# Two tiles of a second projection made among the logits, the first projection done in groups, and the unit diagonal added by GpSimd

### What is the reference?

```python
h = jnp.maximum(_layernorm(x, axis=-1), 0.0)
# L0, STEPS = 2, P_TOP = 0.9; S is adj, X is h
S = S + jnp.eye(n)
R = S / jnp.clip(S.sum(axis=1, keepdims=True), 1e-12)
Xf, Xa = X, X
for s in range(2):
    A = adj_from_feats(Xa)      # softmax of (Xa W1 W2) (Xa W3)^T, kept up to the top 0.9 of the mass of each row
    Xf = R @ Xf
    Xa = A @ Xa
    Z = Z + (Xf @ U1[s] + Xa @ U2[s])
Y = X + Z
x = x + layernorm(Y) * gamma + beta
# L1
h = jnp.maximum(_layernorm(x, axis=-1), 0.0)
B = (adj + adj.T) * 0.5 + jnp.eye(n)
d = where(B.sum(1) > 0, B.sum(1) ** -0.5, 0)
out = x + adj @ (d[:, None] * B * d[None, :]) @ h
```

### What does the change do?

- The unit diagonal of R is added by GpSimd to each loaded row tile of `adj` (a block of 128 x 128), ahead of ScalarE's row sum and of TensorE's transposition. The two identity matmuls in each product with R, in both stages that have them, go. The stored panels now hold the diagonal, so in the last product (where it isn't wanted) GpSimd takes y1's two parts away from the `x` tile in two operations.
- The projection to queries and keys works on groups of two tiles (the last of three): 24 matmuls of 256 or 384 columns for a group, in place of 24 of 128 columns for each tile. The transposed tiles lie in XB for it.
- Two V tiles are made among the second logits, a quarter (six matmuls) after each of eight logits tiles, in the ACC banks. The other nine follow the logits, in BIG.
- The two last V tiles do both first halves, then both second halves, so that U2's first half is given up earlier; the first panel of RG is loaded then, and the second after the last V tile. U2's second half is loaded into X before the logits, its first half split ahead of the last projection.
- The steps of VectorE that read V (nine) and RG (seven in the search) get a new list of places among the 49 evaluations; the last flags are joined after the last RG tile.

```diff
-        v_after = [1 + 8 * i // 5 for i in range(NT)]
+        IN_LOGITS = 2
+        V_AFTER = dict(zip(range(IN_LOGITS, NT), (3, 6, 8, 10, 12, 14, 16, 19, 21)))
+        RG_AFTER = dict(enumerate((25, 29, 32, 36, 39, 43, 46)))
+        def v_bank(i, j):
+            return ACC[j][0:rows(i), :] if i < IN_LOGITS else BIG[i % 2][0:rows(i), j * D:(j + 1) * D]
...
+                if i == NT - 3:
+                    sp.wait_ge(weights_made, NT)
+                    for a in range(2):
+                        sp.dma_start(raw_u2_1()[:, a, :].rearrange("p (k d) -> p k d", d=D),
+                                     u2_1[a * (D // 2):(a + 1) * (D // 2), :].rearrange("(k p) d -> p k d", p=P)
+                                     ).then_inc(u2_loaded, 16)
...
+                if i == NT - 2:
+                    load_panel(0, xa_u_made, NT)
...
-            for i in range(2):
-                load_panel(i, v_made, NT)
-                load_part(i)
+            load_part(0)
+            load_panel(1, v_made, NT)
+            load_part(1)
...
+            for i in range(NT):
+                pool.wait_ge(adj_loaded[i % 2], 16 * uses(i))
+                R = rows(i)
+                d = ar(i)[:, i * P:i * P + R]
+                nc.gpsimd.tensor_tensor(d, d, ident[0:R, 0:R], ALU.add).then_inc(ones_added, 1)
...
+            for i in range(NT):
+                if i == 0:
+                    pool.wait_ge(y1_low, NT)
+                pool.wait_ge(x1_loaded[i % 2], 16 * uses(i))
+                x = stg(i % 2, i)
+                link(nc.gpsimd.tensor_tensor(x, x, nat(XB, 0, i).bitcast(F32), ALU.subtract))
+                nc.gpsimd.tensor_tensor(x, x, nat(XB, 1, i).bitcast(F32), ALU.subtract).then_inc(x1_less, 1)
...
             for i in range(NT):
                 row_max(1, i)
-                if i in (1, 7):
-                    u2_low_part(i // 7)
-            evals = (NT - ACT_TILES) * (HALVINGS[1] + len(AIMS[1]))
-            rg2_after = [v_after[-1] + 8 + 5 * i for i in range(NT)]
+                if i == 1:
+                    u2_low_part(1)
+                if i == 5:
+                    part_step(0)
+                if i == 7:
+                    v_low_part(0)
+                if i == 9:
+                    part_step(1)
+            v_low_part(1)
             def between1(n):
-                if n in v_after:
-                    v_step(v_after.index(n))
-                if n in rg2_after:
-                    rg2_step(rg2_after.index(n))
+                for i, after in V_AFTER.items():
+                    if n == after:
+                        part_step(i)
+                        v_low_part(i)
+                for i, after in RG_AFTER.items():
+                    if n == after:
+                        rg2_step(i)
             search(1, between1)
-            early = len([i for i in range(NT) if rg2_after[i] < evals])
-            for i in range(early, 6):
-                rg2_step(i)
+            rg2_step(7)
             choose(1, 0)
-            rg2_step(6)
-            rg2_step(7)
+            rg2_step(8)
             choose(1, 1)
-            rg2_step(8)
+            rg2_step(9)
...
             for i in range(NT):
                 dve.wait_ge(last_made, i + 1)
-                dve.wait_ge(x1_loaded[i % 2], 16 * uses(i))
+                dve.wait_ge(x1_less, i + 1)
...
-            def project(i, n):
-                pe.wait_ge(t_high, n + 1)
-                pe.wait_ge(t_low, n + 1)
-                c = rows(i)
-                for which in range(2):
+            def project(q):
+                pe.wait_ge(t_high, 2 * NT + GROUPS[q][-1] + 1)
+                pe.wait_ge(t_low, 2 * NT + GROUPS[q][-1] + 1)
+                c = group_columns(q)
+                for which, out_ in ((0, ACC[1][:, 0:c]), (1, keys_bank(q))):
                     m = 0
                     for wh, th in PASSES:
                         for k in range(KB):
-                            last = nc.tensor.matmul(ACC[1][:, which * P:which * P + c], wqk(which, wh, k),
-                                                    tr(n % 2, th, k)[:, 0:c], start=(m == 0),
+                            last = nc.tensor.matmul(out_, wqk(which, wh, k), xt_group(q, th, k), start=(m == 0),
                                                     stop=(m == 3 * KB - 1))
...
-                graph_product(i, i % 2, XA, ACC[0], also=ident_r).then_inc(product_made, 1)
+                graph_product(i, i % 2, XA, ACC[0]).then_inc(product_made, 1)
...
-                if i >= 1:
-                    project(i - 1, 2 * NT + i - 1)
+                if i >= 2 and i % 2 == 0 and i // 2 <= NG - 1:
+                    project(i // 2 - 1)
...
+            def times_u2(i, j, first=0, count=3 * KB):
+                R = rows(i)
+                steps = [(th, uh, k) for th, uh in PASSES for k in range(KB)]
+                for m in range(first, first + count):
+                    th, uh, k = steps[m]
+                    last = nc.tensor.matmul(v_bank(i, j), tr(i % 2, th, k)[:, 0:R], u2(j, uh, k), start=(m == 0),
+                                            stop=(m == 3 * KB - 1))
+                if first + count == 3 * KB:
+                    last.then_inc(v_made if j else xa_u_made, 1)
...
             for i in range(NT):
                 logits(1, i)
+                if 2 <= i < 2 + 4 * IN_LOGITS:
+                    t, quarter = (i - 2) // 4, (i - 2) % 4
...
+                    times_u2(t, quarter // 2, quarter % 2 * 6, 6)
...
+            for i in range(IN_LOGITS, NT - 2):
+                v_free(i)
+                times_u2(i, 0)
+                times_u2(i, 1)
+            for i in (NT - 2, NT - 1):
+                v_free(i)
+                times_u2(i, 0)
+            for i in (NT - 2, NT - 1):
+                times_u2(i, 1)
...
-                graph_product(i, i % 2, XA, ACC[(i + 1) % 2], also=ident_r).then_inc(rg_made, 1)
-                if i == 7:
+                graph_product(i, i % 2, XA, ACC[(i + 1) % 2]).then_inc(rg_made, 1)
+                if i == NT - 2:
                     join_flags(NT)
-                if i == 9:
-                    join_flags(NT + 1)
+            join_flags(NT + 1)
```

More of the change, by code:

```diff
@@ L207, in tr, with group, group_columns, xt @@
             return TR[:, o:o + D] if k is None else TR[:, o + k * P:o + (k + 1) * P]
+        GROUPS = [(i, i + 1) for i in range(0, NT - 3, 2)] + [(NT - 3, NT - 2, NT - 1)]
+        NG = len(GROUPS)
+        def group(i):
+            return min(i // 2, NG - 1)
+        def group_columns(q):
+            return sum(rows(i) for i in GROUPS[q])
+        def xt(i, half):
+            o = (group(i) % 2) * 24 * P + half * 12 * P
+            t = GROUPS[group(i)].index(i)
+            return XB[:, o:o + 12 * P].rearrange("p (k c) -> p k c", k=KB)[:, :, t * P:(t + 1) * P]
+        def xt_both(i):
+            o = (group(i) % 2) * 24 * P
+            t = GROUPS[group(i)].index(i)
+            return XB[:, o:o + 24 * P].rearrange("p (k c) -> p k c", c=3 * P)[:, :, t * P:(t + 1) * P]
+        def xt_group(q, half, k):
+            o = (q % 2) * 24 * P + half * 12 * P + k * 3 * P
+            return XB[:, o:o + group_columns(q)]
+        def keys_bank(q):
+            c = group_columns(q)
+            return ACC[1][:, 2 * P:2 * P + c] if c <= 2 * P else ACC[0][:, 0:c]
         def ar(i):
@@ L259, in gnn_kernel @@
         x1_loaded = [sem(f"x1_loaded{k}") for k in range(2)]
+        ones_added = sem("ones_added")
+        x1_less = sem("x1_less")
         ht_stored = [sem(f"ht_stored{k}") for k in range(2)]
-        tr_stored = [sem(f"tr_stored{k}") for k in range(2)]
+        xt_stored = [sem(f"xt_stored{k}") for k in range(2)]
         h_stored = sem("h_stored")
@@ L311, in gnn_kernel @@
         flags_joined = sem("flags_joined")
+        xa_u_made = sem("xa_u_made")
         v_made = sem("v_made")
@@ L351, in total, with xt_stores, qk_count, raw_u2_1 @@
             return (NT - slot + 1) // 2
[L353 to L359, removed]
+        def xt_stores(q):
+            return sum(len(GROUPS[k]) for k in range(q % 2, q + 1, 2))
+        def qk_count(q):
+            return NB + q + 1
         def bank(n):
             return n % 2 if n < NT else 1
[L365 to L370, removed]
-        u1_first_tile = (NT * D) // N
-        v_after = [1 + 8 * i // 5 for i in range(NT)]
+        u1_first_tile = (NT * D) // N
+        IN_LOGITS = 2
[3 more added lines that the diff above has]
+            return ACC[j][0:rows(i), :] if i < IN_LOGITS else BIG[i % 2][0:rows(i), j * D:(j + 1) * D]
+        def raw_u2_1():
+            return X[:, 0:2 * (N + 8)].rearrange("p (a c) -> p a c", a=2)[:, :, 0:HALF // 2]
+        def halves(t):
+            return t.rearrange("p (a c) -> p a c", a=2)
         block = ctx.enter_context(nc.Block())
@@ L483, in _, with load_panel @@
             load_h(1)
[L484 to L487, removed]
             load_g()
+            def load_panel(i, free, count):
```

(97 more changed lines are left out.)

117 lines of the change are left out of this document (60 added, 57 removed).

### What does the profiler show before the change?

How to read it: one execution, slowest core, us unless ns; L and a number is a source line. 1 busy time by engine, 2 the same in 40 slices (tenths; PEclk the granted TensorE clock), 3 DMA queues, 4 the chain that set the end, 5 groups by cost and what they waited for, 6 DMA issues and landing times.

```text
span 1021.7 us, 10772 instructions
## 1 busy us (share of the span) xinstructions
PE 862.8 (84%) x3923; PEld 688.9 (67%) x3923; DVE 654.3 (64%) x1194; ACT 352.1 (34%) x543; POOL 111.2 (11%) x156
## 2 busy tenths in 40 slices
PE   2767999998679999976995989987776868999997
PEld 2645888786457888764873867665565657877785
DVE  6566888888787875145668899689897224440100
ACT  4654322312112212143647680145354543331000
POOL 2300000000000000000000000036455640000000
PEclk9976999999879989966997999987878979999999
DMA  8904546443011111154564556301114143525674
GB/s 286 289 17 167 189 189 250 152 185 140 21 55 42 42 42 42 42 188 153 174 188 176 210 203 231 105 21 61 35 62 151 53 126 112 161 87 201 232 255 153
DMA packets 63786, 140.08 MB, mean 137 GB/s; under 512 B 6496, under 2 KB 31300, under 8 KB 59492
## 3 DMA queue, kind: packets, MB, share of 16 engines
q1 hardware_dynamic: 63716, 139.26, 39.5%
HBM read 92.43 MB, written 46.80 MB: 136 GB/s over the span
## 4 chain that ended last, share of the span: by engine, by line
PE 44%; DVE 31%; DMA 9%; ACT 8%; issue 4%; POOL 2%; SPq 1%; DVEq 1%; ACTq 0%; POOLq 0%
PE ACC L1592 22%; PE BIG L1707 5%; DVE X L1174 5%; DMA out_dram<-STG 4%; DVE cand L1248 4%; DVE X L1256 4%; PE ACC L1505 3%; PE ACC L1610 3%; DMA PAN<-panels_d 3%; ACT X L865 3%; PE BIG L1572 2%; PE BIG L1560 2%; DVE X L1270 2%; DVE state L1092 2%; PE BIG L1523 2%
## 5 line engine op out<-in xcount | busy, mean ns | idle before, releaser
L1592 PE MATMUL ACC<-XA,PAN 128*128 128x512 f32 (+3 forms) x1452 | 356.3, 405 | 13.7 <-issue 13.7
L1592 PEld LDWEIGHTS ACC<-XA,PAN 128*128 128x128 f32 (+3 forms) x1452 | 276.8, 192 | 82.0 <-issue 16.1
L1174 DVE SCALAR_TENSOR_TENSOR X<-E,state 128x1354 bf16<-128x1354 f32 (+1 forms) x104 | 163.9, 1624 | 0.2
L1592 PE MATMUL ACC<-XB,PAN 128*128 128x512 f32 (+3 forms) x363 | 83.9, 391 | 1.8 <-DMA PAN<-panels_d 1.7
L865 ACT ACTIVATE X<-E,state 128x1354 bf16<-128x1354 f32 (+1 forms) x56 | 79.1, 1414 | 14.7 <-DVE state L1228 14.7
L1592 PEld LDWEIGHTS ACC<-XB,PAN 128*128 128x128 f32 (+3 forms) x363 | 66.4, 184 | 19.1 <-DMA PAN<-panels_d 3.5
L638 POOL TENSOR_SCALAR pairs<-pairs 128x2 f32<-128x2 f32 x12 | 3.9, 322 | 624.3 <-DVE STG L1400 619.1
L1572 PE MATMUL BIG<-ident_r,E 128*128 128x128 f32 (+3 forms) x363 | 48.9, 288 | 25.2 <-DVE E L1316 23.4
L804 ACT ACTIVATE STG<-ACC,state 128x512 f32<-128x512 f32 (+1 forms) x22 | 15.1, 688 | 159.5 <-issue 96.4
L1760 PE MATMUL ACC<-XB,PAN 128*128 128x512 f32 (+3 forms) x242 | 69.2, 450 | 0.0
L790 ACT CAST PAN<-BIG 128x1408 fp32r<-128x1408 f32 x33 | 43.8, 1329 | 73.0 <-PE BIG L1572 73.0
(11 more groups left out here) (189 smaller groups left out, 1105.0 us busy)
## 6 DMA issues: line engine op xcount, KB each, us to landing
PAN<-panels_d SPq DMA_DIRECT2D x22, 1408.0 KB, 6.3
panels_d<-PAN SPq DMA_DIRECT2D x11, 1408.0 KB, 5.7
AR<-in_adj_dram SPq DMA_DIRECT2D x10, 677.0 KB, 7.8
E<-in_adj_dram SPq DMA_DIRECT2D x10, 677.0 KB
E<-in_adj_dram SPq DMA_DIRECT2D x10, 640.0 KB
ht_d<-XB SPq DMA_DIRECT2D x22, 256.0 KB, 3.6
XB<-ht_d SPq DMA_DIRECT2D x11, 512.0 KB, 4.7
xat_d<-TR SPq DMA_DIRECT2D x11, 512.0 KB, 2.6
```

The source lines that it names most:

```text
L1174: nc.vector.scalar_tensor_tensor(out=scratch(len(evaluated))[0:R, :], in0=Et(i), scalar=t_try[0:R, i:i + 1], in1=Et(i), op0=ALU.is_gt, op1 ...
L1592: last = nc.tensor.matmul(acc[0:R, :], pan(slot, ph)[0:c, k * P:k * P + R], nat(rhs, rh, k), start=(m == 0), stop=(m == n - 1))
```

### How fast was the old version?

| what | value |
|---|---|
| median of 3 runs | 1026.09 us |
| lowest, highest | 1019.58, 1027.26 us |
| profiled execution, its time | 1023.83 us |
| profiled execution, span of the trace | 1021.7 us |
| mean granted TensorE clock | 0.915 |
| TensorE matmul busy | 862.8 us (84%) |
| VectorE busy | 654.3 us (64%) |
| ScalarE busy | 352.1 us (34%) |
| GpSimd busy | 111.2 us (11%) |
| chain that ended last | TensorE 44%, VectorE 31%, DMA 9%, ScalarE 8% |

### What was predicted before the run?

After the second logits, TensorE was taken to hold up VectorE first and panel loads to hold up TensorE later. The terms 26 + 10 + 3 - 3 = 36 us gave 990 us, range 968 to 1012 us.

### Faster or slower?

New time over old: 0.9757, so faster.

| what | before | changed |
|---|---|---|
| median | 1025.97 us (4 runs, 1019.58 to 1027.26) | 999.68 us (4 runs, 996.44 to 1002.25) |
| ratio to the kernel before | 1 | 0.9757, 95% interval 0.972 to 0.9795 |
| profiled execution, time and span | 1023.83, 1021.7 us | 996.44, 994.7 us |

The change is faster by 2.4%, about 26 us. The median lies inside the range of the prediction and 10 us above its likeliest value. The profiled execution of the changed kernel is its fastest run, so the traces differ by 27.0 us.

What follows compares the result with a forecast made beforehand.

Steps and rivals of the forecast that it cites:

- 26 us for the stretch from the end of the second logits to the end of RG: Second logits' end to RG's end: RG ending some 23 us sooner, plus most of VectorE's V wait removed, counted as 26 us.
- the 23 us that the forecast had counted for RG by itself: RG's end some 23 us sooner: 12.7 us from two V tiles, about 5 us panel load, 5 us identity pairs.
- the load of the first panel, hidden behind the last half tiles, as 5 us gained: Before RG: loading its first panel during the last half tiles should hide about 5 us of 8.93 us.
- VectorE's wait of 19.4 us for V tiles: Second search: the new places remove most of VectorE's 19.4 us idle time and let RG run closer to the search.
- 10 us from the grouped projection: Choosing stage: 120 projection matmuls of 264 stay, TensorE saves some 16 us, VectorE's choosing needs nearly that period; 10 us counted.
- 3 us in the first R products: First R products: they lose eleven identity pairs, counted as 3 us gained.
- 5 us in RG: RG: identity pairs cost about 0.5 us for each tile, so dropping them gains 5 us.
- 3 us lost at the end: Between a tile's load and last addition: two GpSimd operations of 1.28 us each, store queued ahead, counted as 3 us lost.
- The logits stay about even: Second logits: idle TensorE time takes the eight quarters of V tiles, so no gain or loss was counted.

### Why was the prediction right, and why it was 10 us too low?

The forecast was 990 us, 36 us faster; the change gave 999.68 us, 26 us faster (ratio 0.9757, interval 0.972 to 0.9795). Two causes of the gain are shown. Two of the eleven V tiles were made in TensorE's idle time among the second logits: with all eleven after the logits again the kernel took 1011.14 us, about 10 us more than the changed kernel, part of it by waits of that run's own list of places (6.04 us ahead of the last V tile). And the projection was done in groups: the kernel before with the grouping alone took 1016.83 us against 1023.03 us, about 7 us less. Together that is at most 17 of the 26 us. What the new places of VectorE's steps and the earlier split of U2 are worth by themselves was not tried, so the rest isn't assigned. The main cause of the missing 10 us is one load in the DMA queue: with RG's second panel loaded ahead of the last partial sum's store the changed kernel took 991.52 us (ratio 0.9684, interval 0.9642 to 0.9727), about 8 us less.

- **26 us for the stretch from the end of the second logits to the end of RG.** This is the term that was mis-sized. RG ended 21.8 us sooner after the logits (152.7 us against 174.5 us), close to the 23 us that the forecast had counted for RG by itself. But at VectorE's fourth selection (its choosing of the kept entries for the fourth row tile), where the two kernels run alike again, only 16.7 us were left (169.9 us after the logits against 186.6 us). The term had three flaws.
  - It took the load of the first panel, hidden behind the last half tiles, as 5 us gained. The first panel's load did come forward, and RG's first tile began 1 us after V's end. But RG's second tile needs the second panel, and that load stood in the queue behind a store that waited for VectorE; it left 12.3 us after its place was free (519.8 to 532.1 us), and TensorE idled 9.73 us. With the last two V tiles made whole and both panels loaded after them, the kernel took 999.28 us (ratio 0.9746): this part of the change bought nothing until the second load was moved.
  - It let VectorE's wait of 19.4 us for V tiles go. That wait fell to 0.5 us, but VectorE then waited 8.0 us for copies of V tiles, 5.5 us of it at the last tile but one, whose second half now comes after the first half of the last tile, and 9.5 us at RG steps. VectorE's idle time in the search (length less busy time) fell only from 28.3 to 22.5 us.

```profile
DVE XB L1238 <- ACT XB L923: 8.0, 5, 5.5
```

  - It counted RG's end as the end of the stretch. Before, the weights of the first tile were ready when RG ended, and the next product started its transposition at once. After, RG was no longer last there: TensorE waited 2.03 us for VectorE's weights, and the 22 matmuls behind that took 7.40 us in place of 5.20 us, at a mean granted clock of 0.68 in place of 1.00. The end of RG, the transposition and these matmuls in the changed kernel, and the same 22 matmuls before:

```profile
608.17 7.90 PE L1672 MATMUL ACC<-XA,PAN 128*74 128x512 f32 x33
618.23 1.42 PE L1656 MATMUL BIG<-ident_r,E 128*128 128x128 f32 x11 [2.03 <-DVE E L1400]
622.41 7.40 PE L1873 MATMUL ACC<-XB,PAN 128*128 128x512 f32 x22
...
654.33 5.20 PE L1760 MATMUL ACC<-XB,PAN 128*128 128x512 f32 x22
```

  - With the second panel's load moved, the search took 123.6 us, against 130.7 us in the changed kernel and 137.9 us before, and the fourth selection came 161.9 us after the logits. That is 24.7 us less than before, close to the 26 us.
- **10 us from the grouped projection.** Somewhat too high, within its uncertainty. The choosing stage lost 10.4 us in the changed kernel's trace, but of that 1.6 to 2.7 us are the last group's projection, which ran at full clock in that run (3.84 us) and not in the others (5.40 to 6.52 us). The other traces with groups lost 7.6 to 7.9 us, and the grouping alone gave 7.9 us of stage and about 7 us of time. Single tiles put back into the changed kernel cost only 3 us (1002.77 us), with intervals that overlap. The reason given was right: TensorE's projection fell from 34.8 to 19.0 us of busy time, 15.8 us, and not all of it counted, because VectorE sets part of the period. TensorE's waits for VectorE's low panel parts in this stage grew from 4.7 to 10.7 us:

```profile
PE BIG L1549 <- DVE PAN L1107: 4.7, 3, 2.1
PE BIG L1633 <- DVE PAN L1185: 10.7, 6, 2.5
```

- **3 us in the first R products, 5 us in RG, 3 us lost at the end, all from the diagonal.** With the identity matmuls back and GpSimd's work taken out, the three places showed 0.5, 5.3 and 3.1 us. The last two were sized right, the first too high: TensorE did 3.0 us more in the first R products with the pairs, but its waits for a step of VectorE there fell from 8.9 to 6.4 us. The net is nothing that can be measured (997.63 us, ratio 0.9739, interval 0.9694 to 0.9783).
- **The logits stay about even.** Too low: the stage fell from 34.15 to 30.52 us although TensorE did 48 matmuls more in it. This gain was not in the sum, so it was luck that it made up for a part of what the first term missed. The mean granted clock of the stage was 0.70 before, so it spent part of the stage at 1.2 GHz; TensorE stood idle between the logits tiles, waiting for VectorE's maximum and ScalarE's exponential. With the quarters of the two V tiles among the logits it was 1.00 in the changed kernel's trace, and 0.95 with the second panel's load moved (31.6 us). With all V tiles after the logits it was 0.71 again, and 33.45 us. The Trainium skill says of this, in "TensorE: Matmul & The Clock Gate", section "What's actually happening", that the throttled state is the default and activity releases it; the clocks here agree with that.

Added up, the 27.0 us between the two traces are about 16.7 us in the stretch, 10.4 us in the choosing stage, 1.5 us in the first R products and 3.6 us in the logits, less 2.6 us in the last products and 2.7 us in stages that the change hardly touches.

The chain of waits of the changed kernel at the end of the search shows the place where the lost time still was (start, length, what):

```profile
577.70 7.52 DMA PAN<-panels_d
585.26 5.30 PE ACC L1672 x23
590.73 2.43 issue
593.16 0.75 DVE STG L1245
593.91 1.55 DVE X L1352 x2
```

A panel load, the product that needs it and VectorE's RG step stand one behind the other at the search's end: RG, not the search, decided when the selections could start.

### What carries over to other kernels?

When a buffer is handed over in two parts, follow both parts to their consumers: here the first load came early and gained nothing, because the second one stood in the queue behind a wait for another engine. The order of issue should go by when each transfer's own condition holds, with a store that waits for a slow engine behind the loads that are already free; here two moved lines were worth about 8 us of 1000. Work moved into an engine's idle time should be priced at the stage that it leaves and checked at the stage that it enters, where it can even help, as it did to the clock here. And a stage's length from a single trace should be held against other traces of the same code where they exist: up to 2.7 us of the choosing stage's gain were the clock of one run.

### What was not expected of the hardware?

- A panel load took 0.38 us to start, but it left 12.3 us after its place was free, because the one issuing engine waited for conditions of other transfers ahead of it. The Trainium skill, "DMA: Bandwidth & Descriptors", section "Issuing engines are not separate DMA queues", says that issuing from several engines only saves the sequencer's time to start a transfer, which is usually small. No run here tried a second issuing engine.
- Projection matmuls of 256 columns took nearly the time of those with 128: one group of 24 with 256 columns took 3.12 us in the changed kernel, one of 24 with 128 columns 2.89 us before, both in the same part of the stage and at a mean granted clock of 1.00. So 144 of the projection's 264 matmuls were saved, and those of 256 columns cost little more than the narrow ones. (The last group's matmuls have 330 columns in the trace, not 384, because the last tile has 74 rows.) Before:

```profile
338.48 2.89 PE L1505 MATMUL ACC<-TR,PAN 128*128 128x128 f32 x24
```

and in the changed kernel:

```profile
325.64 3.12 PE L1590 MATMUL ACC<-XB,PAN 128*128 128x256 f32 x24
```
